# Odd tiles project the next tile first, GpSimd takes half of the weight sums, and each transpose gets its own semaphore

**Profile.** One profiled execution on the slowest core, in us unless ns is written; L12 is line 12 of the kernel. 1 busy time (PEld: TensorE's weight loads), 2 busy tenths in 40 slices (PEclk: granted clock), 3 DMA queues, 4 the chain that ended last, 5 costly groups with the idle time before them and its releaser, 6 DMA issues.

```text
span 2738.7 us, 56292 instructions; the slowest of 8 cores (2726.8 to 2738.7 us)
## 1 busy us (share of the span) xinstructions
PE 2501.8 (91%) x16322; PEld 1255.9 (46%) x16322; DVE 1920.3 (70%) x3441; ACT 1267.5 (46%) x2075; POOL 609.1 (22%) x1060
## 2 busy tenths in 40 slices
PE   3899899988899999988889999999999999999995
PEld 1355555554455555554334444444444444444442
DVE  5798898884588888884976566665666566665663
ACT  2589889886588888885112212121112211121110
POOL 4444445441466666550000000000000000000000
PEclk9999999999999999998999999999999999999998
DMA  9566456465245555467354455445553455445443
GB/s 247 127 167 177 126 163 175 128 156 109 89 140 140 142 145 143 125 182 224 83 159 112 108 161 146 129 99 141 145 143 113 108 160 147 127 96 147 144 130 100
DMA packets 416642, 383.91 MB, mean 140 GB/s; under 512 B 313696, under 2 KB 361952, under 8 KB 403424
## 3 DMA queue, kind: packets, MB, share of 16 engines
q1 hardware_dynamic: 402816, 281.75, 40.8%
q10 hardware_dynamic: 13536, 98.57, 10.3%
HBM read 274.34 MB, written 47.19 MB: 117 GB/s over the span
## 4 chain that ended last, share of the span: by engine, by line
PE 44%; DVE 5%; DMA 2%; issue 1%; DVEq 0%; SPq 0%
PE S L1445 27%; PE S L1483 14%; PE S L1425 4%; DMA even<-even 2%; DVE gup L1566 1%; DVE mx L1569 1%; DMA gqT<-gupq 1%; DVE h L717 0%; DVE even L728 0%; DVE asum L1617 0%; DVE asum L1614 0%; DVE wring L1619 0%; DVE gup L1595 0%; DVE gupq L1599 0%; DVE fst L1553 0%
## 5 line engine op out<-in xcount | busy, mean ns | idle before, releaser
L1045 DVE TENSOR_REDUCE nmx<-S 128x1 f32<-128x512 f32 (+3 forms) x1280 | 725.5, 605 | 88.1 <-PE S L922 36.4
L1160 ACT ACTIVATE PT<-S 128x512 bf16<-128x512 f32 (+1 forms) x1152 | 606.5, 577 | 117.8 <-PE S L942 68.7
L1530 ACT ACTIVATE gates<-S,fg 128x1024 f32<-128x1024 f32 x128 | 142.9, 1116 | 773.2 <-PE S L1445 772.9
L1445 PE MATMUL S<-w8g,even 128*128 128x512 fp8e4 x2048 | 465.4, 380 | 31.8 <-DMA even<-even 26.3
L1445 PE MATMUL S<-w8u,even 128*128 128x512 fp8e4 x2048 | 469.1, 383 | 16.3 <-DVE gup L1566 16.3
L1566 DVE TENSOR_TENSOR gup<-S,gates 128x1024 f32<-128x1024 f32 x128 | 156.5, 1223 | 301.1 <-PE S L1445 301.1
L219 PE MATMUL S<-w8g,w8u 128*128 128x512 bf16 x1024 | 345.5, 379 | 1.2 <-DVE h L234 1.2
L981 PEld LDWEIGHTS S<-V,PT 128*128 128x128 bf16 x4352 | 251.4, 98 | 181.8 <-issue 49.3
L1445 PEld LDWEIGHTS S<-w8g,even 128*128 128x128 bf16 x2048 | 199.8, 98 | 278.9 <-issue 42.6
L1445 PEld LDWEIGHTS S<-w8u,even 128*128 128x128 bf16 x2048 | 201.5, 99 | 264.0 <-issue 27.3
L981 PE MATMUL S<-V,PT 128*128 128x65 bf16 x4352 | 298.9, 194 | 25.0 <-DVE oS L1075 23.6
(11 more groups left out here) (139 smaller groups left out, 3062.1 us busy)
## 6 DMA issues: line engine op xcount, KB each, us to landing
wring<-wd_scr ACTq DMA_DIRECT2D x94, 1024.0 KB, 6.2
wr<-wgT SPq DMA_DIRECT2D x64, 512.0 KB, 4.9
wr<-wuT SPq DMA_DIRECT2D x64, 512.0 KB, 4.4
wr<-wdT SPq DMA_DIRECT2D x64, 512.0 KB, 4.9
w8u<-wqp SPq DMA_DIRECT2D x16, 1024.0 KB, 7.2
out<-osb SPq DMA_DIRECT2D x32, 512.0 KB, 3.0
xb<-x SPq DMA_DIRECT2D x16, 512.0 KB, 6.2
a_scr<-oS SPq DMA_DIRECT2D x128, 64.0 KB, 2.4
```

Of the source, the lines that this page charges most:

```text
L1045: vector.tensor_reduce(out=nmx[U % 2][:, a:a + 1], in_=bank(n % 3, w), axis=AX.X, op=ALU.max, negate=True).then_inc(m_max, 1)
L1160: scalar.activation(out=PT[:, a:a + w], in_=slot(r, 0, w), func=AF.Exp).then_inc(slot_free, 1)
L1445: mm = tensor.matmul(out=ps[:, 512 * n:512 * (n + 1)], lhsT=xqT[t % 2][:, 128 * k: 128 * k + 128], rhs=wsb[:, a:a + 512], start=(k == 0), ...
L1530: scalar.activation(out=gates[u % 2][:], in_=psG[:], func=AF.Silu, scale=fg[:, t:t + 1]).then_inc(f_gate, 1)
```

**Timings so far.**

| | before |
|---|---|
| median of 3 runs (lowest to highest) | 2740.38 us (2738.69 to 2741.77) |
| the profiled execution's own time | 2740.34 us |
| its span, slowest of 8 cores | 2738.7 us (2726.8 to 2738.7) |
| TensorE, matmuls | 2501.8 us, 91% |
| VectorE | 1920.3 us, 70% |
| ScalarE | 1267.5 us, 46% |
| GpSimd | 609.1 us, 22% |
| TensorE busy, 1276 to 1400 us (tiles 0 to 2) | 103.43 of 124 us |
| TensorE busy, 1400 to 2664 us | 1241.39 of 1264 us |
| TensorE busy, 2664 us to the end | 46.99 of 75 us |

**Computes.**

```python
x = L0_attn_x                                   # 16 x 2048 x 1024, float32
x = x + attention(layernorm(x)) @ Wo            # 16 heads, causal
x = x + ffn(layernorm(x))

def _act_quant(x):                              # one scale for each token
    scale = 127.0 / clip(max(abs(x), axis=-1), 1e-05)
    return clip(round(x * scale), -128.0, 127.0) / scale
def _weight_quant(w):                           # weights become -1, 0, 1
    scale = 1.0 / clip(mean(abs(w)), 1e-05)
    return clip(round(w * scale), -1.0, 1.0) / scale
def _bitlinear(x, w):
    return einsum('bsi,oi->bso', _act_quant(x), _weight_quant(w))
def ffn(x):                                     # 1024 -> 4096 -> 1024
    gate = silu(_bitlinear(x, w_gate))
    return _bitlinear(gate * _bitlinear(x, w_up), w_down)
```

**Patch.** Three things change. In odd tiles `project(t + 1)` runs ahead of quarter 0 instead of behind it, and VectorE and ScalarE take the work on tile t+1 (residual sum, normalizing, quantizing, the square root) one quarter earlier; even tiles keep the old order. Combinations 1, 3, 5 and 7 run on GpSimd, the others stay on VectorE, each with a semaphore of its own engine, and their stores are placed anew. The four transposes of a tile each have a semaphore, so that none waits for the one before, and the products of `down` wait for the quarter that they read.

```diff
@@ -667,7 +667,7 @@
     next_transpose = {584 + 4 * i: i for i in range(NST)}
 
     f_w_in, f_wo_in = sems("f_w_in", 8), sem("f_wo_in")
-    c_in, c_sum, c_out = sems("c_in", 2), sem("c_sum"), sems("c_out", 2)
+    c_in, c_sum, c_out = sems("c_in", 2), sems("c_sum", 2), sems("c_out", 2)
     r_in = sems("r_in", 3)
     s_sum, d_ps, d_copy, d_sum = (sem("s_sum"), sem("d_ps"), sem("d_copy"),
                                   sem("d_sum"))
@@ -677,7 +677,7 @@
     f_xq, f_xqT = sem("f_xq"), sems("f_xqT", 2)
     f_g_ps, f_u_ps = sem("f_g_ps"), sem("f_u_ps")
     f_gate, f_gup, f_q, f_gT = (sem("f_gate"), sem("f_gup"), sem("f_gupq"),
-                                sem("f_gT"))
+                                sems("f_gT", 4))
     f_o, f_out = sem("f_o"), sems("f_out", 2)
     f_var, f_std = sem("f_var"), sem("f_std")
     aT0 = even[:, 0:2048].bitcast(BF16)
@@ -1343,7 +1343,34 @@
         return gqT[:, INNER * i:INNER * (i + 1)].rearrange(
             "p (j e n) -> p j e n", e=2, n=128)[:, :, e, :]
 
+    def combine(engine, own, c):
+
+        cols = slice(1024 * c, 1024 * (c + 1))
+        b11, b12, b21, b22 = (wring[:, 8192 * b:8192 * (b + 1)][:, cols]
+                              for b in range(4))
+        t1, t2, t4 = (combos[c % 2][:, 1024 * i:1024 * (i + 1)]
+                      for i in range(3))
+        if c < 2:
+            for done in (r_in[0], c_in[0], r_in[1], c_in[1]):
+                engine.wait_ge(done, 16)
+        need(engine, c_out[c % 2], 16 * (c // 2))
+        own.count(engine.tensor_tensor(t1, b12, b11, ALU.subtract,
+                                       saturate=False))
+        own.settle(engine)
+        own.count(engine.tensor_tensor(t2, b22, t1, ALU.subtract,
+                                       saturate=False))
+        own.count(engine.tensor_tensor(b12, b22, b12, ALU.subtract,
+                                       saturate=False))
+        own.settle(engine)
+        engine.tensor_tensor(t4, b21, t2, ALU.subtract,
+                             saturate=False).then_inc(c_sum[c % 2], 1)
+
     with nc.Block() as blk:
+        @blk.gpsimd
+        def _(gpsimd):
+            for c in (1, 3, 5, 7):
+                combine(gpsimd, gown, c)
+
         @blk.sync
         def _(sync):
             def load_tile(t):
@@ -1372,7 +1399,7 @@
 
             def store_combos(c):
 
-                sync.wait_ge(c_sum, c + 1)
+                sync.wait_ge(c_sum[c % 2], c // 2 + 1)
                 sync.dma_start(
                     out=wd_scr[4:7, :, 512 * c:512 * (c + 1)].rearrange(
                         "h p n -> p h n"),
@@ -1386,7 +1413,7 @@
                     out=wring[:, 8192 * b:8192 * (b + 1)].bitcast(BF16),
                     in_=wd_scr[b]).then_inc(done, 16)
             for t in range(NTILE):
-                for c in {1: (2, 3), 2: (6, 7)}.get(t, ()):
+                for c in {2: (6, 7)}.get(t, ()):
                     store_combos(c)
                 if t % 2 == 1 and t >= 3:
                     store(t - 2, t - 2)
@@ -1395,20 +1422,19 @@
                     transpose_xq(t + 1)
                 if t + 2 < NTILE:
                     load_tile(t + 2)
-                for c in {0: (0,), 1: (4,)}.get(t, ()):
+                for c in {1: (2, 3)}.get(t, ()):
                     store_combos(c)
                 if t % 2 == 0:
                     need(sync, d_ps, 7 * (t // 2))
                 for Q in range(4):
                     sync.wait_ge(f_q, 4 * t + Q + 1)
-                    need(sync, f_gT, 16 * (4 * t + Q))
                     a = INNER * (t % 2) + 1024 * Q
                     sync.dma_start_transpose(
                         out=gqT[:, a:a + 1024].rearrange(
                             "p (c n) -> p c n", c=8),
                         in_=gupq[:, 1024 * Q:1024 * (Q + 1)]).then_inc(
-                            f_gT, 16)
-                for c in {0: (1,), 1: (5,)}.get(t, ()):
+                            f_gT[Q], 16)
+                for c in {0: (0, 1), 1: (4, 5)}.get(t, ()):
                     store_combos(c)
             store(NTILE - 1, NTILE - 1)
             store(NTILE - 2, NTILE)
@@ -1430,6 +1456,8 @@
                 mm.then_inc(f_o_ps, 1)
 
             def gate_up(t):
+                if t % 2 == 1 and t + 1 < NTILE:
+                    project(t + 1)
                 tensor.wait_ge(f_xqT[t % 2], 16 * (t // 2 + 1))
                 for Q in range(4):
                     u = 4 * t + Q
@@ -1449,18 +1477,17 @@
                                     rhs=wsb[:, a:a + 512],
                                     start=(k == 0), stop=(k == 7))
                         mm.then_inc(done, 1)
-                    if Q == 0 and t + 1 < NTILE:
+                    if Q == 0 and t % 2 == 0:
                         project(t + 1)
 
             def down(p):
 
-                tensor.wait_ge(f_gT, 16 * (8 * p + 4))
                 need(tensor, f_o, 2 * p)
                 if p == 0:
-                    tensor.wait_ge(c_sum, 8)
+                    for b in range(2):
+                        tensor.wait_ge(c_sum[b], 4)
                 for i, (name, y, load, blk_, first) in enumerate(products7):
                     if i == 2:
-                        tensor.wait_ge(f_gT, 16 * 8 * (p + 1))
                         tensor.wait_ge(d_copy, 3 * p + 1)
                         tensor.wait_ge(s_sum, 2 * p + 1)
                     if i == 3:
@@ -1479,6 +1506,10 @@
                         pos = ringpos[n % 3]
                         tensor.wait_ge(r_in[n % 3], 16 * (n // 3 + 1))
                     for j in range(16):
+                        if i < 2 and j % 4 == 0:
+                            tensor.wait_ge(f_gT[j // 4], 16 * (2 * p + 1))
+                        if i == 5 and j % 4 == 0:
+                            tensor.wait_ge(f_gT[j // 4], 16 * (2 * p + 2))
                         a = 8192 * pos + 512 * j
                         mm = tensor.matmul(
                             out=(psX, psY)[y], lhsT=a_block(name, j),
@@ -1520,7 +1551,7 @@
 
             for t in range(NTILE):
                 for Q in range(4):
-                    if Q == 2 and t + 1 < NTILE:
+                    if Q == 2 - t % 2 and t + 1 < NTILE:
                         root(scalar, t + 1)
                     u = 4 * t + Q
                     scalar.wait_ge(f_g_ps, u + 1)
@@ -1532,8 +1563,8 @@
                         scale=fg[:, t:t + 1]).then_inc(f_gate, 1)
                 if t == 2:
 
-                    scalar.wait_ge(c_sum, 8)
                     for b in range(2):
+                        scalar.wait_ge(c_sum[b], 4)
                         scalar.wait_ge(c_out[b], 16 * 4)
                     load_block(2)
                 if t % 2 == 0 and t > 0:
@@ -1544,6 +1575,7 @@
         def _(vector):
             def residual(t):
                 x2t = x2[t % 4]
+                need(vector, f_o, 2 * (t // 2 - 1))
                 vector.wait_ge(f_x_in[t % 2], 16 * (t // 2 + 1))
                 vector.wait_ge(f_o_ps, t + 1)
                 vector.tensor_tensor(x2t[:], psO[:], xb[t % 2][:],
@@ -1588,7 +1620,8 @@
                     out=mx[:, 7:8], in0=mx[:, 6:7], scalar1=fu[:, t:t + 1],
                     scalar2=127.0, op0=ALU.mult, op1=ALU.mult))
                 vown.settle(vector)
-                need(vector, f_gT, 16 * 4 * t)
+                for Q in range(4):
+                    need(vector, f_gT[Q], 16 * t)
 
             def rounding(t, Q):
                 q4 = slice(1024 * Q, 1024 * (Q + 1))
@@ -1600,32 +1633,10 @@
                     out=gupq[:, q4], in0=gup[:, q4], scalar1=MAGIC,
                     scalar2=None, op0=ALU.subtract).then_inc(f_q, 1)
 
-            def combine(c):
-
...
             def sums(p):
 
-                vector.wait_ge(f_gT, 16 * 8 * (p + 1))
+                for Q in range(4):
+                    vector.wait_ge(f_gT[Q], 16 * (2 * p + 2))
                 if p == 0:
                     for b in range(2):
                         vector.wait_ge(c_out[b], 16 * 4)
@@ -1679,21 +1690,28 @@
                 output(p, 0, 1, psX, f_o)
 
             for t in range(NTILE):
+                early = t % 2 == 1
+                if early and t + 1 < NTILE:
+                    residual(t + 1)
                 product(t, 0)
                 if t + 1 < NTILE:
-                    residual(t + 1)
-                if t in (1, 2):
-                    combine(4 * t - 2)
+                    if early:
+                        normalized(vector, t + 1, x2[(t + 1) % 4])
+                    else:
+                        residual(t + 1)
                 product(t, 1)
                 if t + 1 < NTILE:
-                    normalized(vector, t + 1, x2[(t + 1) % 4])
-                if t in (1, 2):
-                    combine(4 * t - 1)
+                    if early:
+                        quantized(vector, t + 1)
+                    else:
+                        normalized(vector, t + 1, x2[(t + 1) % 4])
+                if t == 2:
```

(9 more changed lines are left out.)

**Estimate beforehand.** The prediction took VectorE to set the pace before the first down product and TensorE to bound the kernel from there on. Its terms, 26 + 19 + 6 = 51 us, gave 2689 us, range 2677 to 2706.

**After the run.** Change in run time: -1.4%.

The changed kernel took 2702.67, 2705.17 and 2702.99 us against 2738.69 to 2743.04 us before: a ratio of 0.9864, with a 95% interval of 0.9844 to 0.9883. An execution in which one die ran at a lower clock (the changed kernel had one, at 3045.84 us) is left out of every ratio here, before and after alike. The profiled execution took 2702.67 us, with a span of 2701.1 us (2686.3 to 2701.1 over the cores) beside 2738.7.

A forecast was written before the change was run, and what follows sets the result against it.

The forecast's parts named there:

- the new order of the odd tiles: At 14 pair boundaries: TensorE's 22.6 us of waits for the even tile's transposed input go, plus about 3 us for restarts: 26 us.
- the head: Before the first down product, where VectorE sets the pace: four of eight weight-block combinations go to GpSimd, counted as 19 us.
- VectorE loses 4 x 4.84 us: Before the first down product: four combinations of 4.84 us each leave VectorE, 19.4 us, of which 19 us were counted.
- a slow GpSimd: Before first down: GpSimd needs 35 us a combination instead of 10, losing 45 us there, 2753 us; chance of slower 0.04.
- the end: At the kernel's end: TensorE's waits for four serial transposes overlap with a semaphore each; 6 us counted of 3 x 3.08 us.
- the 10.96 us of the first transpose: At the kernel's end: TensorE's wait for the first of four transposes, taken to contain the 1.5 us spacing from rounding.

**Why the prediction was right in direction and range, and what it sized wrongly.**

The prediction was 2689 us, with 2677 to 2706 as its range; the kernel took 2702.67 to 2705.17 us. It forecast 51 us and about 37 came, so the time lies in the range, but near its slow end. The stretches of TensorE's timeline show 36.6 us of gain; of the 14.4 us missing, 11.6 us are missing ahead of the first down product.

**The main cause.** Two thirds of the gain come from the new order of the odd tiles. Before, TensorE waited 22.6 us at 14 pair boundaries for the next even tile's transposed input, because only one quarter of the odd tile stood between its quantizing and its use. With the projection, the residual sum and the quantizing one quarter earlier, the stretch from the end of the first down product to the last tile fell from 1233.5 to 1208.7 us. With the old order alone put back it was 1234.9 us and the waits stood there again, 23.8 us in 14 pieces. The prediction took 26 us for this step; 24.8 us came. Its mechanism held too: it expected the transpose to land some 5 us before it is needed, and in the pair of tiles looked at it landed about 5.7 us before.

**The step that was mis-sized: the head.** The prediction took four sums of 4.84 us off VectorE and counted 19 of these 19.4 us. On the median core the stretch from the first gate matmul to the first down matmul fell by 7.4 us, from 123.3 to 115.9 us. The step "VectorE loses 4 x 4.84 us" left out that GpSimd's work costs VectorE time too. GpSimd's own price was guessed rightly, 2.0 to 2.5 us an addition against an estimate of 2.5 us. But while an addition runs, VectorE's scaling and rounding instructions stand until it is over: seven of them take 1.65 to 2.49 us instead of 0.69 to 0.82 us, 10.1 us in all, in a stretch where VectorE sets the pace (on the slowest core). With GpSimd's additions cut to 64 of 1024 columns the stretch fell to 106.1 us and the kernel to 2696.26 us: the collision and what followed from it cost 9.8 us on the median core. Not all of that is VectorE's: on one core TensorE's longest wait there was 9.90 us, and the 16 matmuls behind it took 5.63 us at a granted clock of 0.61 of full speed; with the additions cut the wait was 3.61 us and they took 3.61 us at 1.00. That makes 7.4 + 9.8 = 17.2 us, near the 19 us counted, but this is in part chance: with all sums on VectorE in the new order the stretch took 129.5 us, so there the split was worth 13.6 us with the collision and 23.4 us without it, while the new order or the new places of the sums and stores (which of them is not shown) took 6.2 us back. The forecast named a slow GpSimd as its risk; GpSimd was not slow, it stood in VectorE's way.

The Trainium skill, in "SBUF — State Buffer", section "Who interferes with whom", states that GpSimd and a VectorE instruction in a mode that uses both pairs of SBUF ports, which `tensor_scalar` can enter, exclude each other for a whole instruction, and that the order of issue decides who blocks. This trace agrees: four `tensor_scalar` instructions of VectorE end 0.55 us after the GpSimd addition that they met, and where, in the kernel with the additions cut, VectorE began first GpSimd's addition grew from 0.30 to 0.81 us. The same section says that a `tensor_reduce` never contends on trn2; here VectorE's maximum over 1024 columns took 1.22 us beside a running GpSimd addition as elsewhere.

**The smaller step: the end.** The prediction counted 6 us for overlapping the last four transposes. On the median core the end fell by 4.4 us; with the transposes alone made to wait for each other again, it rose by 3.3 us, so that much belongs to the overlap; the other 1.1 us was not taken apart. The step took the landings after the first, 3.08 us each, to fold into one. They did not: the issue of a transpose behind others that are under way held SyncE's queue 4.69 to 7.67 us for the third of the four, against 1.22 us for the shortest one, and with each made to wait no issue took over 1.30 us. The prediction also read the 10.96 us of the first transpose as the usual case. It was that of a slow core: in the kernel before it took 10.96 and 11.96 us on the two slowest cores, and 3.8 to 6.1 us on the other six.

**What to carry to other kernels.**

When an engine waits a little at every turn of a loop, follow that wait back to the last free place in the schedule: here moving a tile's preparation by one quarter removed 24.8 us without removing any work. Before giving VectorE's work to GpSimd, list which VectorE instructions will run beside it, and count their wait, not only GpSimd's duration: 19.4 us taken off VectorE were worth 9.3 us in the old order and 13.6 us in the new one, where 9.8 us more came once GpSimd's additions were cut short. And a wait at the end of a kernel is read from all cores, since the slowest core shows it at its worst.

**What was not expected of the hardware.**

- The granularity of the collision: VectorE's instruction of 0.7 us waits for the end of a GpSimd addition of 2 us, four times in a row.
- The issue of a DMA transpose on SyncE took 1.22 us at the shortest, and 4.69 to 7.67 us for the third of four with earlier ones under way; with each made to wait for the one before, the third and fourth landed 3.04 to 3.09 us after their issue.
- The new order made a small wait of its own: in tile 1 the projection for tile 2 now waits 2.7 to 3.3 us on every core for its attention input, once, which no later tile shows.
